# Routing of a top-2 expert layer: its chain on VectorE moved to earlier projection pairs

**Profile.** How to read it: one execution, slowest core, us unless ns; L and a number is a source line. 1 busy time by engine, 2 the same in 40 slices (tenths; PEclk the granted TensorE clock), 3 DMA queues, 4 the chain that set the end, 5 groups by cost and what they waited for, 6 DMA issues and landing times. The chain is left out here.

```text
span 2841.1 us, 64197 instructions
## 1 busy us (share of the span) xinstructions
PE 2492.1 (88%) x25131; PEld 1454.7 (51%) x25131; DVE 1570.8 (55%) x2607; ACT 1791.9 (63%) x2682; POOL 738.2 (26%) x1006
## 2 busy tenths in 40 slices
PE   7888988887788989969999999999999997789872
PEld 4555555554677766643333333333334366567651
DVE  5767768576775567745455545445555357520232
ACT  3443535343565435538999999999999943356430
POOL 2203021120000046931212121122211104454465
PEclk9999999998999899989999999999999998799986
DMA  7800000000200014575666776765667334478667
GB/s 256 280 25 1 1 1 1 1 1 11 37 1 1 1 57 150 163 137 113 107 108 132 127 116 122 114 107 103 121 128 117 50 111 155 156 258 268 235 234 240
DMA packets 252048, 308.90 MB, mean 109 GB/s; under 512 B 100592, under 2 KB 180208, under 8 KB 251632
## 3 DMA queue, kind: packets, MB, share of 16 engines
q1 hardware_dynamic: 237392, 269.49, 40.3%
q0 software_dynamic: 12288, 33.57, 3.5%
q10 hardware_dynamic: 2080, 1.84, 0.2%
HBM read 157.23 MB, written 147.59 MB: 107 GB/s over the span
## 5 line engine op out<-in xcount | busy, mean ns | idle before, releaser
L1816 ACT ACTIVATE at_PT<-at_pS 128x1024 f32<-128x1024 f32 (+2 forms) x1152 | 1002.4, 1238 | 9.6 <-PE at_pS L1843 9.4
L1670 POOL TENSOR_SCALAR_AFFINE_SELECT at_PT<-at_PT 128x256 f32<-128x256 f32 (+1 forms) x384 | 197.8, 524 | 820.5 <-ACT at_PT L1816 820.0
L1843 PE MATMUL at_pS<-hd_QT,hd_KT 99*32 99x512 bf16 (+3 forms) x5120 | 317.1, 351 | 8.4 <-DVE at_QT L1788 4.9
L1843 PE MATMUL at_pS<-at_QT,at_KT 99*32 99x512 bf16 (+3 forms) x5120 | 319.1, 348 | 2.5 <-issue 0.7
L1767 DVE COPY md_y<-at_pO 128x512 f32<-128x512 f32 x64 | 44.3, 692 | 475.5 <-PE at_pO L1861 470.5
L1861 PE MATMUL at_pO<-at_PT,at_V 128*32 128x512 f32 (+3 forms) x2560 | 292.1, 529 | 0.5 <-POOL at_PT L1670 0.3
L1861 PE MATMUL at_pO<-at_PT,hd_V 128*32 128x512 f32 (+3 forms) x2560 | 286.8, 529 | 0.2 <-issue 0.2
L2417 PE MATMUL tl_bank<-tl_W,tl_xT 128*128 x896 | 238.4, 404 | 23.3 <-issue 21.5
L1843 PEld LDWEIGHTS at_pS<-hd_QT,hd_KT 99*32 99x32 bf16 x5120 | 111.5, 95 | 269.3 <-ACT at_PT L1816 174.1
L1843 PEld LDWEIGHTS at_pS<-at_QT,at_KT 99*32 99x32 bf16 x5120 | 117.9, 95 | 253.8 <-ACT at_PT L1816 162.5
L457 ACT ACTIVATE la_ft<-la_ft 128x1024 f32<-128x1024 f32 x128 | 135.2, 1057 | 161.2 <-DVE la_ft L280 161.0
(11 more groups left out here) (377 smaller groups left out, 4310.7 us busy)
## 6 DMA issues: line engine op xcount, KB each, us to landing
tl_xin<-rows_in SPq DMA_DIRECT2D x56, 512.0 KB
score_terms<-at_parts SPq DMA_DIRECT2D x60, 384.0 KB, 5.9
rows_in<-la_zeros SPq DMA_DIRECT2D x8, 2048.0 KB, 7.8
rotated_qk<-qk_qkT SPq DMA_DIRECT2D x16, 1024.0 KB, 4.5
at_qk<-rotated_qk SPq DMA_DIRECT2D x60, 256.0 KB, 4.2
rows_out<-md_y SPq DMA_DIRECT2D x28, 512.0 KB
rows_out<-tl_yout SPq DMA_DIRECT2D x28, 512.0 KB
rows_in<-la_zeros SPq DMA_DIRECT2D x4, 3072.0 KB, 10.9
```

The source lines that it names most:

```text
L1670: nc.gpsimd.affine_select(out=d, in_=d, compare_op=ALU.is_ge, fill=0.0, base=0, pattern=of, channel_multiplier=-1).then_inc(masked, 1)
L1816: nc.scalar.activation(PT[u % 6][:, 0:banks, 0:width], pS[u % 3][:, 0:banks, 0:width], ACT.Exp, scale=HD ** -0.5).then_inc(exp_done, 1)
L1843: last = mm(pS[u % 3][r:r + 32, b, col:col + 512 - off], KT[par][0:KS, h, kb * P + r:kb * P + r + 32], QT[par][0:KS, h, c * 512 + off:(c + ...
```

**Old kernel.**

- median of 3 runs: 2839.42 us (2833.55 to 2851.24)
- the profiled execution: time: 2842.83 us
- the profiled execution: span: 2841.1 us, mean granted clock 0.951
- TensorE matmul busy: 2492.1 us (88%)
- VectorE busy: 1570.8 us (55%)
- ScalarE busy: 1791.9 us (63%)
- GpSimd busy: 738.2 us (26%)
- DMA: 308.90 MB, mean 109 GB/s

**Computes.**

```python
# B, S, H = 4, 2048, 256; E = 32 experts, top 2 of them for each token
def _layernorm(x): ...                  # no gain or bias, eps 1e-5
x = L0_attn_x                                                     # (4, 2048, 256)
x = x + _L0_attn_ref(_layernorm(x), ...)                          # linear attention with random features
x = x + _L0_ffn_ref(_layernorm(x), ...)                           # soft mixture of experts
x = x + _L1_attn_ref(_layernorm(x), Wq, Wk, Wv, Wo)               # rotary, causal; ends in out @ Wo.T
x = x + _L1_ffn_ref(_layernorm(x), router_w, expert_weights)

def _L1_ffn_ref(x, router_w, expert_weights):
    logits = jnp.einsum('bsh,eh->bse', x, router_w)
    rw = jax.nn.softmax(logits, axis=-1).reshape(T, E)
    x_flat = x.reshape(T, H)
    vals, idx = jax.lax.top_k(rw, TOP_K)
    w_masked = jnp.zeros_like(rw).at[jnp.arange(T)[:, None], idx].set(vals)
    def body(acc, we):
        w_e, W_e = we
        return (acc + x_flat * w_e[:, None] @ W_e, None)
    out_flat, _ = jax.lax.scan(body, jnp.zeros((T, H)), (w_masked.T, expert_weights))
    return out_flat.reshape(B, S, H)
```

**Patch.** The routing of batches 0 to 2 moves ahead on VectorE. Norms stand behind the last pair of their own batch (pair 7, 15, 23 in place of 8, 16, 24), scaling and first choice together behind the next pair, the second choice and the counts one pair after each other. `offsets` and `places` of group 0 stand behind pairs 11 and 12 (14 and 15 before), of batch 1 behind 27 and 28 (30 and 31 before), `places(2)` behind pair 30 (after the loop before). TensorE's `rank` moves from n = 13, 21, 29 to 11, 19, 27. `less` stays behind its pair. The scatter of tile i of the first group waits for 13 + i projected pairs in place of 17 + i * 3 // 4. The routing of batch 3 keeps its code.

```diff
--- before.py
+++ after.py
@@ -2032,7 +2032,7 @@
 
             def scatter_beside(g, i):
                 if g == 0:
-                    pool.wait_ge(projected, 17 + i * 3 // 4)
+                    pool.wait_ge(projected, 13 + i)
                 else:
                     pairs = {1: i - 7, 2: 24 + 2 * i}[g]
                     if pairs > 0:
@@ -2220,24 +2220,23 @@
                     last.then_inc(rc_ready, 1)
                 if p == 2:
                     quotient(v, dve, keep["aT1"], keep["OT"]).then_inc(last_divided, 1)
-                b, x = p // 8 - 1, p % 8
-                if b >= 0:
+                b, x = (p + 1) // 8 - 1, (p + 1) % 8
+                if 0 <= b < B - 1:
                     if x == 0:
                         norms(b)
                     if x == 1:
                         scaled(b)
+                        first(b)
                     if x == 2:
-                        first(b)
+                        second(b)
                     if x == 3:
-                        second(b)
-                    if x == 4:
                         count(b)
-                    if x == 5:
+                    if x == 6:
                         less(b)
-                if p == 14:
-                    offsets(0)
-                if p == 15:
-                    places(0)
+                if p in (11, 27):
+                    offsets(p // 16)
+                if p in (12, 28):
+                    places(p // 16)
                 if p == 17:
                     name(0)
                     weights(0)
@@ -2246,10 +2245,7 @@
                 if p == 23:
                     weights(1)
                 if p == 30:
-                    offsets(1)
-                if p == 31:
-                    places(1)
-            places(2)
+                    places(2)
             norms(3)
             scaled(3)
             name(1)
@@ -2432,13 +2428,13 @@
                     turn(n - 1, X[:, 2 * n - 2:2 * n, :])
                 if n >= 2:
                     logits(n - 2)
-                if n == 13:
+                if n == 11:
                     rank(0)
                 if n == 16:
                     turn_which(0)
-                if n == 21:
+                if n == 19:
                     rank(1)
-                if n == 29:
+                if n == 27:
                     rank(2)
             turn_which(1)
             pe.wait_ge(w_loaded, 2 * DC * 8 * 16)
```

**Outcome.** The kernel now needs 0.56% more time.

| | before | after |
|---|---|---|
| median | 2838.84 us (11 runs, 2833.55 to 2851.24) | 2856.42 us (11 runs, 2847.76 to 2861.62) |
| ratio after / before | | 1.0056, 95% interval 1.0041 to 1.0070 |
| the profiled execution: time | 2842.83 us | 2853.49 us |
| the profiled execution: span | 2841.1 us | 2851.7 us |

The change made the kernel slower by 0.56%, some 16 us (the two medians lie 17.6 us apart). It stays within 1%, as forecast, but near the top of the range, five times as far from before as the 3 us that the sum gave.

The account below looks back on a forecast made before the run. VectorE and TensorE hand each other work in the projection-pair loop, neither free. Products beginning 6 us later less 3 us of TensorE stall gave 2839.4 + 6 - 3 = 2842 us, range 2826 to 2858.

Parts of the forecast that it names:

- within 1%: Whole kernel: the time after the change stays within 1% of before, chance 0.89; slower by over 1% had 0.06.
- the 3 us that the sum gave: Whole kernel: net of products beginning 6 us later and 3 us less stall, 2839.4 + 6 - 3 = 2842 us.
- the 20.5 us: Projection-pair loop, 2296 to 2440 us before: VectorE's additions waited this long for projections; moved work could fill some.
- 11 us of vector work ahead of the last addition: End of the pair loop: estimated extra VectorE work, with two lots of place work at about 5.4 and 5.5 us.
- 4 to 6 us of it absorbed: Pair loop: the part of the 11 us of added vector work expected to be absorbed before the last addition.
- 3 us given back at the start of the products: TensorE before 2472.74 us: mean gain taken from its 17.15 us stall if the scatter burst moves away.
- scatters that start some 7 us sooner: Second group's scatters, held 23.52 us until 2443.90: would start some 7 us sooner and run beside the last projections.
- TensorE's stall of 17.15 us behind ScalarE: Before 2472.74 us, amid the second group's scatter burst: part of this stall would go, 3 us as mean.
- 5 to 7 us: Start of the products: they begin this much later than the 2440.29 us of the first loaded transposes.
- The strongest slower case: Heavy pairs stall TensorE at all three batches, 11 us stay, 17 us stall stays and a second appears: 2867 us.

**Why the prediction held in its range, and why its sum was wrong.**

**What the measured outcome came from.** The main cause of the 16 us is a wait that the change made longer, VectorE's for ScalarE's square root. Three runs show it. With ScalarE's root put ahead of the copy and the centring in the changed kernel, nothing else touched, the ratio to the kernel before fell from 1.0056 (1.0041 to 1.0070) to 1.0013 (1.0001 to 1.0025), some 12 of 16 us. With the norms alone moved one pair sooner in the kernel before, the ratio was 1.0035 (1.0019 to 1.0050), 10 us. With `places` of batches 1 and 2 put back behind the last pair in the changed kernel it was 1.0068 (1.0051 to 1.0086), and with the root ahead as well 1.0032 (1.0018 to 1.0045). The single traces go the same way: from the first addition of a pair to the end of the span it is 543.1 us before and 551.0 us with the norms alone moved, and 548.3 us with the whole change and 538.7 us with the root ahead in it. The mechanism, at the norms of batch 1 in the kernel after (timeline of VectorE, TensorE and ScalarE together; L2362 are transposes, L2279 is their copy, L2300 the centring, L98 the reciprocal in the norms; brackets hold the idle time before):

```profile
2369.21 0.60 PE L2362 MATMUL tl_bank<-all_ident,all_X 128*128 128x128 f32 x4
...
2369.38 0.21 DVE L96 TENSOR_SCALAR tl_ln_ve<-tl_ln_var 128x16 f32<-128x16 f32 x1
...
2372.03 0.60 ACT L2279 ACTIVATE tl_xT<-tl_bank 128x512 f32<-128x512 f32 x1 [3.58 <-issue]
2372.52 0.89 ACT L2300 ACTIVATE all_X<-all_X,tl_nmean 128x256 f32<-128x256 f32 x2
...
2373.43 1.28 ACT L2290 ACT_TABLE_LOAD   x1
...
2374.73 0.21 ACT L2290 ACTIVATE tl_ln_t<-tl_ln_ve 128x16 f32<-128x16 f32 x1
2374.97 0.25 DVE L98 RECIPROCAL tl_ln_t<-tl_ln_t 128x16 f32<-128x16 f32 x1 [5.38 <-ACT tl_ln_t L2290]
...
2376.57 0.69 DVE L2080 TENSOR_TENSOR all_X<-all_X,tl_bank 128x512 f32<-128x512 f32 x1
...
2377.32 1.11 PE L2362 MATMUL tl_bank<-all_ident,all_X 128*128 128x128 f32 x4 [4.86 <-DVE all_X L2080]
```

The variance (L96) is ready at 2369.6 us. But the root (L2290, 2374.73) stands in ScalarE's program behind the copy of the same pair, two centrings and a table load, and ScalarE gets to the copy only at 2372.03 (the trace gives no reason for 2.2 us of that). VectorE waits 5.38 us with the next addition behind it, and TensorE then waits 4.86 us for that addition. In the kernel before, the norms stood one pair later, and ScalarE had its table in place and was already waiting:

```profile
2367.59 0.21 DVE L96 TENSOR_SCALAR tl_ln_ve<-tl_ln_var 128x16 f32<-128x16 f32 x1
2367.84 0.22 ACT L2294 ACTIVATE tl_ln_t<-tl_ln_ve 128x16 f32<-128x16 f32 x1 [5.28 <-issue]
...
2368.09 0.25 DVE L98 RECIPROCAL tl_ln_t<-tl_ln_t 128x16 f32<-128x16 f32 x1 [0.28 <-issue]
```

The pair that lay between the last statistics and the norms was the time in which ScalarE did its part. The change took it away on VectorE and left ScalarE's order as it was. The table load of 1.28 us agrees with the Trainium skill, "ScalarE: Activation LUTs", section "What ACT_TABLE_LOAD costs", which gives 1283 ns for any set. The same section adds a drain of 1380 ns to every switch; here the root starts 0.02 us behind the load and the load 0.02 us behind the centring, so no such drain shows, and the measurement decides.

**The ledger of the first part.** From the first to the last addition of a pair the change added 17.4 us (156.1 against 138.7 us). The rows give: 10.9 us of work of `places` that used to run behind the last addition, 8.0 us of longer waits for the root (11.2 against 3.2), 3.8 us in which scaling, now directly behind the norms, waits for the last router logits (none before), less 5.9 us of waits for projections that were filled. That makes 16.8 us, from one trace of each kernel.

**The step that failed.** The prediction said that moving the first batch's statistics ahead would fill some of the 20.5 us in which VectorE's additions waited for projections, and it had no term for waits inside the moved work. In the two traces 5.9 us of that waiting was filled, but 8.0 + 3.8 = 11.8 us of new waits came with it. Both hand-overs to other engines (variance to ScalarE, logits from TensorE) could be read in the code: the moved function held a wait, and the order of the engine that answers it was left alone.

**The terms that the sum had.** The prediction put 11 us of vector work ahead of the last addition, 4 to 6 us of it absorbed and 3 us given back at the start of the products. In the kernel before, with `places` of batches 1 and 2 alone put behind pair 30, ahead of the last addition, that addition came 10.5 us later (149.2 against 138.7 us after the first). So nothing was absorbed. ScalarE's copy of the fifth expert product was only 0.6 us late (178.6 against 178.0 us), so nearly all was given back. The time was 2840.65 us against 2839.23 us, ratio 1.0002 (0.9990 to 1.0013). So both parts were mis-sized, and their net of 3 us lies inside what this interval allows. The measured loss came from a term that wasn't in the sum.

The prediction had the giving back come from scatters that start some 7 us sooner and so move away from TensorE's stall of 17.15 us behind ScalarE. The scatters of the second group did not start sooner: 147.1 us after the first addition, against 145.9 us before. It was the products that began later against them, their first transposes 18.9 us after those of the kernel before (the prediction had 5 to 7 us), and the longest such stall was then 7.43 us. That the stall would shrink was right, by another way than the one forecast, and 3 us was too little for it: the 17.4 us of the first part were 9.6 us at the fifth product.

**Why the range held all the same.** The range reached 2858 us, and the median came to 2856.42 us, with single executions up to 2861.62 us. The term that cost most was missing, so that the time stayed inside is in part luck.

**The strongest slower case** of the prediction, heavy pairs that follow each other and a full stall on top, gave 2867 us. The stall did not stay whole, and what stalled the pairs was in large part the root rather than their vector work (12 of 16 us went with the root).

**What stays open.** Between the changed kernel with the root put ahead (1.0013) and the kernel before, about 4 us are left, which may hold the wait for logits (5.6 us in that trace) and the lower granted clock; no run separates them. With `places` of batches 1 and 2 put back as well, 9 us are left (1.0032): neither the root nor the moved `places` explains these, and they may lie in the same waits, in heavy pairs that now follow each other, or in the scatters of the first group. The earlier scatter limit of the first group may cost some 6 us or nothing: with the old limit the ratio was 1.0034 (1.0020 to 1.0049). The profiled executions differ by 5.4 us before the stage that was changed, in unchanged code with a granted clock of 0.86 against 0.93 at 750 to 800 us. The traces speak against the change as the reason: the changed kernel reached its first addition at 2292.64 us with the root ahead and at 2294.89 us with the old limit, both sooner than the kernel before (2297.97 us).

**What to carry to other kernels.**

When a step with a hand-over inside it is moved ahead on one engine, move the answering instruction ahead on the other too: here a root left behind one copy, two centrings and a table load cost more than everything else that was moved. Before costing the moved work, write down for each wait in it what the other engine has in front of its answer at that place. And work put in front of the last step of a phase can be free if the phase behind it would have stalled anyway, as the 10.5 us here were: look at a point some steps into the next phase, not at the end of the first.

**What the runs showed of the hardware.**

**ScalarE stood still while GpSimd issued scatters without a pause.** The waits that the trace calls "remote" have no recorded cause, but they fall into the burst. In the kernel before, the scatters of the second group ran back to back from 2443.90 to 2471.48 us (22 of them, one per 1.27 us). ScalarE copied until 2452.30 us, then waited 12.06 us until 2464.36 us, in the middle of the burst, 7.13 us until 2472.09 us, at its end, and 2.29 us more behind it; the fifth product's copy came 32.1 us after the first scatter of that burst. In the three other kernels with `places` of batches 1 and 2 behind the last addition that distance was 32.0, 32.1 and 32.2 us, whatever had delayed the scatters. With `places` ahead of it, 16 scatters ran before the first products, then GpSimd itself waited for a product (8.73 us in the kernel after), and ScalarE's wait was one of 9.64 us that ended 2.4 us behind the sixteenth scatter.

From the last addition to the copy of the fifth product it took 39.2 to 39.4 us in the four kernels with `places` behind it, and 29.4 to 31.6 us in the four with `places` ahead of it. These 8 to 10 us less are why the work in front of the last addition was nearly free. The likely reason, read from the traces and not tested, is that the burst then runs beside the last projections and the limit by products cuts it short. What ScalarE waits for there isn't shown.

**The stall of TensorE was paid twice.** After its 4.86 us wait, the projection of a pair, 8 matmuls, took 3.76 us in the kernel after, and 1.97 us shortly before it:

```profile
2367.40 1.97 PE L2355 MATMUL tl_bank<-fr_W,md_ay 128*128 128x256 f32 x8
...
2379.79 3.76 PE L2355 MATMUL tl_bank<-fr_W,tl_ay 128*128 128x256 f32 x8
```

That is the step from 2.4 to 1.2 GHz, as the granted clock shows (the third figure from the end of each row), 1.00 in the stretch around the first and 0.50 behind the wait:

```profile
2364.00:2372.00 8.00, 8.00 (x53) 7.33 (x53) 4.71 (x17) 4.42 (x9) 5.97 (x7) 1.00 0.70 214
2377.32:2383.60 6.28, 6.23 (x20) 4.97 (x20) 4.03 (x7) 1.39 (x3) 1.93 (x2) 0.50 0.71 208
```

From the first to the last addition the mean granted clock was 0.88 before and 0.82 after, and TensorE's busy time for the same 624 matmuls 113.87 and 120.88 us (the stretches, with span, busy time by engine, then granted clock, DMA share and GB/s):

```profile
2297.97:2436.66 138.69, 113.87 (x624) 97.63 (x623) 103.33 (x279) 45.31 (x89) 31.97 (x32) 0.88 0.52 163
```

```profile
2303.37:2459.51 156.14, 120.88 (x624) 102.74 (x623) 113.23 (x307) 46.29 (x90) 38.50 (x39) 0.82 0.48 150
```

The Trainium skill, "TensorE: Matmul & The Clock Gate", section "Part 1: The HAM clock gate", says that half the clock is the state at rest and that activity releases it. The rows agree: the clock was whole while TensorE was busy all of 8.00 us, and half behind its wait of 4.86 us.
